# Cross-attention: ScalarE's copy of each turned tile moved two key tiles later, and the extra product pairs moved

### Which function is being tuned?

```python
h = _ln(x, ln2_g, ln2_b)
q = (h @ ca_wq + ca_bq).reshape(Bx, Lx, H, HD) * scale     # H = 16, HD = 8
k = (y @ ca_wk + ca_bk).reshape(Bx, Ly, H, HD)             # Ly = 1601
v = (y @ ca_wv + ca_bv).reshape(Bx, Ly, H, HD)
q = _apply_rope(q, cos[:Lx], sin[:Lx])
k = _apply_rope(k, cos[:Ly], sin[:Ly])
a = _attn(q, k, v, causal=False).reshape(Bx, Lx, E)        # softmax over the 1601 keys
x = x + (a @ ca_wo + ca_bo)
```

### What does the change do?

ScalarE's copies of turned tiles (S, keys, Q, A) are written `COPY_LATER = 2` key tiles later in its list: a tile turned in key tile `kt` is copied behind the exponential of `kt + 2`. The place where TensorE turns the output A moves from key tile 3 to 5, and the output projection P from 5 to 7. The three extra pairs of products for the maxima move from the ends of key tiles 2, 6 and 10 to those of 3, 9 and 12. The numbers of instructions, buffers and banks stay.

```diff
@@ cross_attention
     for kt in range(KT):
         FIRST[kt] = next(left)
-        if kt in (2, 6, 10):
+        if kt in (3, 9, 12):
             LAST_PAIR[kt] = next(left)
     assert next(left, None) is None
     KEYS_AT = {2: 0, 4: 1, 6: 2, 8: 3}
-    SHIFTED_KT, VALUES_KT, ATTENTION_KT, PROJECT_KT, QUERY_KT = 0, 1, 3, 5, 10
+    SHIFTED_KT, VALUES_KT, ATTENTION_KT, PROJECT_KT, QUERY_KT = 0, 1, 5, 7, 10
+    COPY_LATER = 2
@@ block.scalar
                     probabilities(s, kt)
                     if kt == 0 and s >= 1:
                         values_copy(s - 1)
-                    if kt == SHIFTED_KT:
+                    turned = kt - COPY_LATER
+                    if turned == SHIFTED_KT:
                         shifted_copy(s + 1)
-                    if kt in KEYS_AT:
-                        keys_copy(s + 3, KEYS_AT[kt])
-                    if kt == QUERY_KT:
+                    if turned in KEYS_AT:
+                        keys_copy(s + 3, KEYS_AT[turned])
+                    if turned == QUERY_KT:
                         queries_copy(s + 3)
-                    if kt == ATTENTION_KT and closes(s):
+                    if turned == ATTENTION_KT and closes(s):
                         output_copy(s - 1)
```

### Where does the old version spend its time?

One profiled execution on the slowest core, in us unless ns is written; L12 is line 12 of the kernel. 1 busy time (PEld: TensorE's weight loads), 2 busy tenths in 40 slices (PEclk: granted clock), 3 DMA queues, 4 the chain that ended last, 5 costly groups with the idle time before them and its releaser, 6 DMA issues. The chain is left out here.

```text
span 3187.9 us, 56869 instructions
## 1 busy us (share of the span) xinstructions
PE 2919.6 (92%) x20328; PEld 2019.7 (63%) x20328; DVE 1925.5 (60%) x4052; ACT 1702.0 (53%) x3991; POOL 320.7 (10%) x391
## 2 busy tenths in 40 slices
PE   7999999999999999999999589788888888888887
PEld 6888878888888888788888466443333333333334
DVE  5666666666666666566666777775555455544551
ACT  4555556556555555565555256424545444544545
POOL 1002002002010020020020232310010000100000
PEclk9999999999999999999999899867878677876978
DMA  2100100100101001001000000100000000000000
GB/s 68 37 3 7 35 5 5 37 5 5 37 5 37 3 7 35 5 5 37 5 6 23 14 1 0 53 22 1 22 23 1 22 1 22 22 1 1 1 1 22
DMA packets 34770, 50.95 MB, mean 16 GB/s; under 512 B 4201, under 2 KB 31217, under 8 KB 32625
## 3 DMA queue, kind: packets, MB, share of 16 engines
q1 hardware_dynamic: 34672, 49.61, 4.7%
HBM read 26.53 MB, written 14.68 MB: 13 GB/s over the span
## 5 line engine op out<-in xcount | busy, mean ns | idle before, releaser
L636 DVE TENSOR_REDUCE mx<-S 128x1 f32<-128x402 f32 x1024 | 572.6, 572 | 407.2 <-PE S L348 404.8
L1812 DVE TENSOR_REDUCE ca_mxc<-ca_ring 128x1 f32<-128x402 f32 x1024 | 533.3, 570 | 381.5 <-PE ca_ring L1649 378.3
L532 ACT ACTIVATE prob<-S,negm 128x402 f32<-128x402 f32 (+1 forms) x1024 | 605.6, 595 | 249.5 <-DVE negm L639 248.1
L439 PE MATMUL tb<-identf,prob 128*128 128x128 f32 (+1 forms) x3328 | 503.4, 274 | 4.8 <-ACT prob L532 4.8
L439 PEld LDWEIGHTS tb<-identf,prob 128*128 128x128 f32 (+1 forms) x3328 | 407.5, 140 | 83.4 <-issue 24.2
L346 PE MATMUL S<-cTh,qh 128*128 128x402 f32 x1024 | 428.0, 418 | 8.7 <-ACT prob L532 6.6
L540 ACT COPY pT<-tb 128x512 f32<-128x512 f32 (+1 forms) x512 | 215.9, 422 | 378.9 <-PE tb L439 378.9
L645 DVE COPY pT<-tb 128x512 f32<-128x512 f32 x512 | 349.5, 683 | 112.0 <-PE tb L439 112.0
L1747 ACT ACTIVATE ca_pT<-ca_st 128x1024 f32<-128x1024 f32 (+1 forms) x416 | 404.0, 1029 | 14.7 <-PE ca_st L1663 14.5
L372 PE MATMUL pO<-pT,V 128*64 128x256 f32 (+1 forms) x3328 | 399.7, 385 | 0.0
L1649 PE MATMUL ca_ring<-ca_KX,ca_QM 64*128 64x402 f32 x1024 | 322.1, 538 | 38.9 <-ACT ca_QM L1761 15.5
(11 more groups left out here) (220 smaller groups left out, 3335.3 us busy)
## 6 DMA issues: line engine op xcount, KB each, us to landing
kv_scratch<-kv SPq DMA_DIRECT2D x8, 1664.0 KB, 6.6
ca_kvb<-kv_scratch SPq DMA_DIRECT2D x8, 1664.0 KB, 7.0
Mr<-M SPq DMA_DIRECT2D x64, 128.0 KB, 2.0
ctx_tok<-in_ctx SPq DMA_DIRECT2D x8, 768.0 KB
out<-xs SPq DMA_DIRECT2D x4, 256.0 KB, 2.3
wq_sb<-in_L_xattn_wq SPq DMA_DIRECT2D x1, 512.0 KB, 4.3
wk_sb<-in_L_xattn_wk SPq DMA_DIRECT2D x1, 512.0 KB, 5.1
wv_sb<-in_L_xattn_wv SPq DMA_DIRECT2D x1, 512.0 KB, 5.0
```

What stands on the lines that cost most here:

```text
L439: last = nc.tensor.transpose(tb[g % 2][0:w, i * P:(i + 1) * P], prob[:, k % 2, kt * P:kt * P + w], identf[:])
L532: nc.scalar.activation(prob[:, k % 2, c * CH:c * CH + CH - lo], S[:, c, lo:CH], ACT.Exp, bias=negm[:, k % 2:k % 2 + 1], accum_out=dens[:, ...
L636: nc.vector.reduce_max(mx4[:, k % 2, c:c + 1], S[:, c, 0:CH], AX.X).then_inc(mx_c, 1)
L1812: nc.vector.reduce_max(mxc[:, t % 2, qt, j, c:c + 1], bank(("M", t, m))[:, 0:CH], AX.X).then_inc(r_dve, 1)
```

### How fast was the old version?

| what | value |
|---|---|
| median of 3 runs | 3184.12 us (3164.49 to 3195.45) |
| the profiled execution's own time | 3189.72 us |
| its span | 3187.9 us |
| busy share of the span: PE, DVE, ACT, POOL | 92%, 60%, 53%, 10% |
| normalisations (one for each task) from 2200 to 3000 us | 24, so one task in 33.3 us |
| PE busy, 2200 to 3000 us | 170 to 172 us of each 200 us |
| granted clock of TensorE, 2200 to 3000 us | 0.76 to 0.79 |

### Faster or slower?

The kernel now needs 9.9% less time.

The changed kernel takes 2866.61 us (2862.23 to 2870.11), the kernel before 3181.3 us over the same series; the ratio is 0.9012, 95% interval 0.8966 to 0.9058.

The account below looks back on a forecast made before the run. No engine was full: TensorE and ScalarE waited for each other, and the gaps lowered the clock. Idle 2.5 us less and busy about 26 us gave 28.5 us a task, saving 155 us over 32: 3030 us, between 2960 and 3095.

Parts of the forecast that it names:

- The lockstep: ScalarE waits 276.4 us for turned keys, TensorE 89.3 us for exponentials; running two exponentials first, ScalarE finds the tile ready.
- The copied bank: The third ring user behind a turn wants its bank again about one and a half tiles later; short stalls, not long.
- The idle time: TensorE idles 4.9 us of each task; about half, 2.5 us, was expected to go.
- The sum: Over 32 tasks of 33.3 us, each falls to 28.5 us, 4.8 us less, saving 155 us.
- the guess of "half": About half of TensorE's 4.9 idle us per task, 2.5 us, was expected to go.
- limit of about 19 us for VectorE: VectorE, with 16 pairs of products at 1.06 us each, limits a task at about 19 us and causes some stalls left.
- The clock: TensorE's granted clock in this stage rises from 0.79 to 0.85 to 0.9, making busy time about 26 us per task.
- the ratio of one kind of product: Eight value products take 1.08 us at half clock, 0.64 otherwise; used to put full-clock busy time at 23 to 24 us.
- the lower end of the range: 2960 us for the whole kernel, if the clock stays nearly full.
- The base of the sum: The starting time per task in this stage, 33.3 us, taken for 32 tasks.
- The other side: Later copies hold ring banks, stalling maxima products in every turned tile; one more microsecond per task gives 3216 us; slower: 0.04.

### Why the direction was right and the size was less than half

**Main cause.** ScalarE's copy of a turned tile stood in its list behind the exponential of the same key tile, so ScalarE waited for TensorE's turn while the next exponential lay ready, and TensorE then waited for that exponential. With the copies alone moved two tiles later and everything else as before, the kernel took 2874.22 us (0.907 of the kernel before in the same series), against 2866.61 us for the whole change (0.9012). The waits were 203.9 us of ScalarE for turned keys and 67.4 us of TensorE for exponentials in 600 us, and both are gone. The gain came by two ways: the waits went, and with them the clock at half.

**The lockstep: right.** The prediction said that ScalarE would run two exponentials before it needed the turned tile, and that the tile would be there. It is: in the view of the changed kernel, from 2200 to 2800 us, ScalarE has no wait for turned keys, and TensorE's score products none for an exponential.

**The copied bank: right in kind.** Short stalls for the bank of a copied tile were foreseen. With the extra pairs left in the turning tiles they came, 15.0 and 13.2 us in 600 us and at most 0.5 us each. With the pairs moved they are gone. The moved pairs and output places together are worth some 8 us in the medians (2874.22 to 2866.61), but the intervals of the two ratios overlap, so this gain is not shown.

**The idle time: too timid.** The sum let half of TensorE's 4.9 idle us of a task stay. Only 1.0 us stayed. The step that failed is the guess of "half", which no row bore out: only the direction of the waits had been read, not which of them would be left. This made the sum 1.5 us too long for a task. What is left ends with VectorE's maxima (24.1 of 25.8 us idle in 600 us), which the prediction named as the cause of some stalls. Its limit of about 19 us for VectorE does not follow from its own numbers: 16 pairs of 1.06 us are 17.0 us, and VectorE was busy for 17.2 us a task in the changed kernel (464.33 us over 27 tasks).

**The clock: the largest miss.** The sum took a clock of 0.85 to 0.9 and so 26 us of busy time for a task. The clock came out at 1.00 and busy time at 21.3 us, 4.7 us less. There are two parts to this. The prediction let the clock rise about halfway to full, as it let about half of the idle time go. In the runs the two do not go in step: with six products put into each of six gaps of a task, the kernel before still left TensorE 57.8 of 600 us idle (before: 88.2 us), and the clock was 1.00 throughout the stretch, not part of the way. And the busy time at the full clock was put at 23 to 24 us, from the ratio of one kind of product; it is 21.3 us. The kernel before with added products bears this out, though its waits stayed: 542.20 us busy over 21 tasks are 25.8 us, and less 36 products of 0.111 us each some 21.8 us are left (an estimate, from the measured cost of these products in the changed kernel). Why the ratio was too mild is not settled. So the lower end of the range, 2960 us, meant for a clock that stays nearly full, was 93 us too high as well.

**What the clock is worth.** The low clock is not a property of this kernel's own products: with the gaps filled by products that nobody reads, and ScalarE's list untouched, the kernel took 3058.49 us and not 3184.9, 126 us less for more work. The same products put into the changed kernel cost 128 us (one run). Added work cannot by itself bring fixed lists forward, so the clock gives at least 126 us, and at most 254 us, if the added products showed in full there too; the remaining 61 to 189 us of the 315 are the waits themselves. With the same products in both kernels, both at clock 1.00 from 2200 to 2800 us, the change was still worth 64 us. The runs do not settle where between these bounds the clock's share lies, nor whether it is the larger one, since added products and gaps overlap. The Trainium skill, page "TensorE: Matmul & The Clock Gate", Part 1, says of the clock gate that "activity releases the throttle"; the kernel before with added products agrees, with 1.00 against 0.77 in the same 600 us.

**The base of the sum.** 33.3 us for a task was read from the full steps; over all 31 steps the mean was 31.9 us before and is 21.7 us now. This made the forecast gain a little larger, not smaller, so it explains none of the miss.

**The other side** that the prediction named, slower through ring banks held too long, did not come. But a slow side existed in the other half of the change: with the pairs and the output moved and the copies left where they were, the kernel took 3358.49 us, 5.8% more than before. An extra pair behind a turn had kept TensorE at work while ScalarE copied. Moved, it left a longer gap (a mean wait of 1.1 to 1.4 us behind the three turns that lost their pair, where it had been at most 0.4 us): in all 7.1 us of waits for the exponential in a task and not 3.7, at a clock of 0.69.

### What carries over to other kernels?

Where two engines each run an ordered list, put a copy that waits for the other engine behind the work that the other engine needs next; here one tile of distance gave 2908.14 us (one run) and two gave 2866.61, from about 3180. When a stage shows TensorE's clock between its two levels, work out the time both at the clock as it is and at the full clock, and give the full one weight if the change removes the gaps behind which the trace shows the clock fall. Judge the parts of a schedule together: the same moved pairs and output places cost 5.8% with early copies and nothing with late ones.

### What did the runs show of the hardware that was not expected?

Added products made a kernel faster: 1152 unread products of 64 rows and 256 columns, put where TensorE waited, brought 3058.49 us for 3184.9 us, as the granted clock of the stage rose from 0.77 to 1.00. The same products cost 128 us where the clock was full already.

Short waits were enough to go with a low clock. In the kernel before no wait of the scores for an exponential is longer than 1.5 us in TensorE's own rows from 2200 to 3000 us, and still 97 of 190 stretches of 2 us in the stage were below 0.99.

Neither the idle share nor the longest wait told the clock alone. With the copies one tile later TensorE was idle for 34.4 of 600 us and none of its waits exceeded 0.5 us, yet 19 of the 190 stretches were below 0.99. In the kernel before with added products it was idle for 57.8 us, with waits of up to 1.0 us, and none was. What else decides it, these runs leave open.
